# Normalising the tokens behind attention on ScalarE instead of VectorE

### Which function is being tuned?

```python
x = x + layernorm(attention(layernorm(x)))     # causal, 16 heads of 32, with biases
x = x + layernorm(ffn(layernorm(x)))           # silu(gate) * up, 2048 wide, then down
# layernorm(x) = (x - mean) / sqrt(var + 1e-5), no weights
```

### What does the change do?

In both stages xn is made by ACT as x1 times rstd plus a bias, and DVE only makes the bias, minus mean times rstd. DVE waits for the previous tile's xn before it overwrites rstd. In ACT's order the new instruction stands behind the root of the turn and ahead of `extra` and of the next turn's `xt_hi`.

```diff
+        x1_shift = sem("x1_shift")
...
                     if t <= TT:
                         slots = range(0 if t < TT else 1, 2 if t else 1)
                         root((2 + 2 * b) * TT + min(2 * t + 1, 2 * TT), slots[0], len(slots))
+                    if 1 <= t <= TT:
+                        e1 = b * TT + t - 1
+                        act.wait_ge(x1_shift, e1 + 1)
+                        nc.scalar.activation(xn[:, e1 % 2, :], x1[:, e1 % 2, :], ACT.Identity, bias=shift[:, 1:2], scale=rstd[:, 1:2]).then_inc(xn_ready, 1)
                     extra(t)
...
                         vec.wait_ge(std_ready, 2 * TT + b * (TT + 1) + t + 1)
+                        vec.wait_ge(xn_ready, 2 * TT + b * TT + max(t - 1, 0))
                         step(nc.vector.reciprocal(rstd[:, slots], std[:, slots]))
                     if first:
                         centred(y[:, e % 2, :], y[:, e % 2, :], 0).then_inc(y_ready, 1)
                     if second:
-                        centred(xn[:, e1 % 2, :], x1[:, e1 % 2, :], 1).then_inc(xn_ready, 1)
+                        nc.vector.tensor_scalar(shift[:, 1:2], mv[:, 1, 0:1], rstd[:, 1:2], -1.0, ALU.mult, ALU.mult).then_inc(x1_shift, 1)
```

### Where does the old version spend its time?

One profiled execution on the slowest core, in us unless ns is written; L12 is line 12 of the kernel. 1 busy time (PEld: TensorE's weight loads), 2 busy tenths in 40 slices (PEclk: granted clock), 3 DMA queues, 4 the chain that ended last, 5 costly groups with the idle time before them and its releaser, 6 DMA issues.

```text
span 1045.4 us, 15785 instructions
## 1 busy us (share of the span) xinstructions
PE 985.0 (94%) x5584; PEld 759.8 (73%) x5584; DVE 691.4 (66%) x1327; ACT 406.6 (39%) x691; POOL 674.0 (64%) x445
## 2 busy tenths in 40 slices
PE   3888999999999999986979999999999999999997
PEld 2766766776777667753768888888888888888786
DVE  6675878877697778867676445655455877777622
ACT  4214555555115555545233222343323433333232
POOL 4203888799535888797245545579789768767253
PEclk9988999999999999999999999999999999999999
DMA  6321333323421333231333332333321322211143
GB/s 221 95 67 48 87 97 85 87 75 80 129 81 43 95 90 82 68 87 41 102 122 99 98 108 97 131 111 114 110 97 61 114 77 79 82 61 60 40 132 131
DMA packets 50754, 96.30 MB, mean 92 GB/s; under 512 B 10624, under 2 KB 11136, under 8 KB 50432
## 3 DMA queue, kind: packets, MB, share of 16 engines
q1 hardware_dynamic: 50144, 95.20, 29.8%
q10 hardware_dynamic: 544, 0.26, 0.1%
HBM read 61.61 MB, written 8.39 MB: 67 GB/s over the span
## 4 chain that ended last, share of the span: by engine, by line
PE 78%; DVE 11%; POOL 4%; ACT 2%; issue 2%; DMA 2%; SPq 1%; ACTq 0%; POOLq 0%; DVEq 0%
PE ps L1550 19%; PE ps L1551 19%; PE ps L1552 19%; PE ps L1630 6%; PE ps L1606 6%; PE ps L1664 5%; DVE ps L1238 2%; PE ps L1678 1%; POOL p_sum L683 1%; DMA x_in<-x 1%; DVE p_sum L1201 1%; DVE xt_lo L1215 1%; PE ps L1638 1%; DVE stats L1376 1%; DVE stats L1381 1%
## 5 line engine op out<-in xcount | busy, mean ns | idle before, releaser
L1238 DVE CUSTOM_DVE_ANT_0 ps<-ps,mask_q 128x384 f32<-128x384 f32 (+7 forms) x256 | 190.0, 780 | 68.5 <-PE ps L1606 65.5
L1630 PE MATMUL ps<-q_stack,k_stack 98*128 98x512 f32 (+3 forms) x384 | 116.7, 381 | 10.1 <-ACT p_own L919 4.5
L699 POOL TENSOR_TENSOR gu_lo<-gu_raw,gu_hi 128x1024 fp32r<-128x1024 f32 x32 | 77.8, 2433 | 72.3 <-ACT gu_hi L998 72.1
L1606 PE MATMUL ps<-k_stack,q_stack 96*128 96x512 f32 (+3 forms) x384 | 109.6, 368 | 4.3 <-DVE m_full L1238 3.0
L1550 PE MATMUL ps<-xt_hi,gu_hi 128*128 128x512 f32 x288 | 112.9, 392 | 0.0
L1551 PE MATMUL ps<-xt_lo,gu_hi 128*128 128x512 f32 x288 | 112.5, 390 | 0.0
L1552 PE MATMUL ps<-xt_hi,gu_lo 128*128 128x512 f32 x288 | 112.3, 390 | 0.0
L1348 DVE TENSOR_TENSOR h<-ps,silu 128x512 f32<-128x512 f32 x30 | 20.7, 691 | 106.7 <-PE ps L1552 101.0
L1606 PEld LDWEIGHTS ps<-k_stack,q_stack 96*128 96x128 f32 x384 | 67.5, 194 | 31.9 <-DVE m_full L1238 15.2
L1630 PEld LDWEIGHTS ps<-q_stack,k_stack 98*128 98x128 f32 x384 | 62.6, 192 | 36.0 <-ACT p_own L919 9.5
L705 POOL TENSOR_TENSOR dn_lo<-dn_raw,dn_hi 128x512 fp32r<-128x512 f32 x48 | 74.0, 1542 | 20.0 <-ACT dn_hi L1005 20.0
(11 more groups left out here) (204 smaller groups left out, 2509.7 us busy)
## 6 DMA issues: line engine op xcount, KB each, us to landing
gu_raw<-gu_w SPq DMA_DIRECT2D x48, 512.0 KB, 3.5
dn_raw<-dn_w SPq DMA_DIRECT2D x48, 256.0 KB, 2.6
x_in<-x SPq DMA_DIRECT2D x32, 256.0 KB, 4.0
q_stack<-st_hi SPq DMA_DIRECT2D x128, 64.0 KB, 2.0
k_stack<-st_hi SPq DMA_DIRECT2D x128, 64.0 KB, 2.0
qk_raw<-qk_w SPq DMA_DIRECT2D x16, 256.0 KB, 3.0
q_stack<-st_lo SPq DMA_DIRECT2D x64, 64.0 KB, 2.0
k_stack<-st_lo SPq DMA_DIRECT2D x64, 64.0 KB, 2.0
```

Source lines behind the costliest of these rows:

```text
L699: nc.gpsimd.tensor_tensor(gu_lo[:, s], gu_raw[:, s], gu_hi[:, s].bitcast(F32), ALU.subtract).then_inc(gu_split, 1)
L1238: nc.vector.tensor_tensor_reduce(out=scores, in0=scores, in1=mask_q[:, SEQ - (t + 1) * P:], scale=1.0, scalar=MASKED, op0=ALU.add, op1=ALU ...
L1606: last = nc.tensor.matmul(bank[:, 0:width], q_stack[0:QK_ROWS, s, h, t * P:(t + 1) * P], k_stack[0:QK_ROWS, s, h, half * CH:half * CH + wi ...
L1630: last = nc.tensor.matmul(bank[:, at_col:at_col + n * P], k_stack[0:ROWS, s, h, kt * P:(kt + 1) * P], q_stack[0:ROWS, s, h, t * P:(t + n) ...
```

### What were the times without the change?

| what | value |
| --- | --- |
| median of the runs | 1045.89 us |
| the profiled execution: time, span | 1047.14 us, 1045.4 us |
| busy share of the span: PE, DVE, POOL, ACT | 94%, 66%, 64%, 39% |
| first stage, 278 to 314 us: PE, DVE, ACT, POOL busy | 33.95, 31.82, 6.82, 11.28 us of 36.00 |
| second stage, 519 to 552 us: PE, DVE, ACT, POOL busy | 27.40, 24.22, 11.58, 12.85 us of 33.00 |
| PE waits for the normalised tile in the first stage | 2.0 us in 2 waits |
| PE waits for the normalised tile in the second stage | 5.6 us in 3 waits |

### What was predicted before the run?

The prediction took the tail loop as bound by DVE, POOL's addition and ACT's in-order queue. First stage 3.2 us plus second stage 4.7 us made 7.9 us slower, so 1053.8 us; range 1050.0 to 1057.5.

### What happened to the run time?

Change in run time: +0.93%.

The changed kernel takes 1055.52 us, the median of 5 runs (1052.01 to 1057.31), beside 1045.42 us for the kernel before in 5 runs (1043.65 to 1046.32). The ratio is 1.0093, with a 95% interval of 1.0069 to 1.0117: some 9.7 us slower.

The account below looks back on a forecast made before the run.

Parts of the forecast that it names:

- DVE's freed time would be hidden behind POOL: In both attention tails, DVE's freed time, about 0.3 us per tile, mostly becomes waiting for POOL's addition.
- Half a microsecond per turn with a copy in the loop: xt_hi waits behind ACT's normalisation: 0.5 us per tile, six tiles in the first stage, four in the second.
- The tile that reaches its transposes later: In each stage the last transposes see their tile some 0.45 us later (0.20 + 0.80 against 0.54).
- ACT's copies for the first feed-forward chunks moving behind the normalisation: Second stage: parking copies and gu_hi delay xt_hi some 1.7 us in the fifth turn; one dn_hi copy about 0.6 us.
- the end of the first stage: First stage: 6 x 0.5 us, its last turns sized like the others, plus 0.45 for the last transposes.

### Why was the prediction right in direction and size, and which terms it left out?

The main cause of the measured 9.7 us is the place of ACT's new instruction in ACT's queue. It waits for a bias that DVE makes behind its normalisation of y, and the next turn's rounding copy, which DVE needs for the low part, stood behind it. With that copy moved ahead of it, and the normalisation left on ACT, the kernel took as long as the kernel before (ratio 0.9995, 0.9976 to 1.0014, against 1.0093); the same move without the change was worth nothing (0.9995). The forecast was 7.9 us, 3.2 in the first stage and 4.7 in the second, nearly all of it by this mechanism. Point by point:

- **That DVE's freed time would be hidden behind POOL** held in turns without a value projection. Before, POOL's addition and DVE's work beside it ended within 0.05 us of each other there. In the first stage's early turn with no copy in the loop the change won 0.17 us, less than the 0.3 us forecast, and it came from POOL's addition, which got about as much shorter, not from DVE's own time. A full turn with a value projection is ended by DVE's work instead: with the copy ahead of the normalisation one such turn fell from 4.77 to 4.44 us, by all that DVE got lighter (0.54 less 0.21 us).
- **Half a microsecond per turn with a copy in the loop** held in all turns but one: 0.43 to 0.53 us in the first stage, 0.45 and 0.46 us in the undisturbed turns of the second.
- **The tile that reaches its transposes later**, forecast at 0.45 us, measured 0.45 us for the last tile of the first stage (0.87 to 1.32 us from the reciprocal to the transposes), and some 0.52 us for the last of the second (from the last start of y's normalisation to the transposes 0.98 us more, less the 0.46 of a turn).
- **ACT's copies for the first feed-forward chunks moving behind the normalisation**: the two parking copies and `gu_hi`, forecast at 1.7 us for their turn, measured 1.75 us for the whole turn; the `dn_hi` copy, forecast at 0.6 us, measured 0.50 us (its turn's 0.96 less the 0.46 of an undisturbed one). With these the second stage grew by 4.60 us up to the last transposes, against 4.7 forecast.
- **What was sized too small: the end of the first stage.** The forecast took 0.5 us for each of six turns and nothing behind the last transposes. The last of these turns, in which DVE has no further y to add, grew by 1.25 us (from 3.45 to 4.70 us, from y's normalisation to the next reciprocal). Before, the low part and the value projection's addition ran there beside POOL's addition. Afterwards DVE was idle for 1.36 us until the copy behind ACT's normalisation was done, and both came behind it. The same wait of 1.36 us came once more behind the last bias, and from the last transposes to the next attention's first matmul it was 3.01 us instead of 2.63. So the first stage lost 4.30 us instead of 3.2: 0.17 us won early, 2.39 us lost in five turns, 1.25 in the last, 0.45 for the last tile and 0.38 behind it. PE's clock has a small part in this. In the changed kernel it stood at the lower level (granted clock 0.50) from 309.4 to 314.8 us, behind a wait of 3.42 us. With the change in the first stage alone the granted clock in the same stretch was 0.68, PE still had to wait for ACT's tile before the last transposes, and the stage was only 0.2 us shorter (34.29 against 34.50 us).
- **What was left out: PE's clock behind the second stage.** From the last transposes on PE works without a gap, so each product that takes 0.43 us at the lower level instead of 0.23 us at the upper adds to the time. The lower level lasted some 2.9 us there before and some 5.4 us after (granted clock 0.50 from 555.0 to 559.7 us, 0.92 in the mean from 559.7 to 566.0 us). From those transposes to DVE's first record behind the first down product it was 11.41 us instead of 10.28, 1.1 us more.

The two waits of 1.36 us at the end of the first stage, in the changed kernel's timeline:

```profile
314.63 0.69 DVE L1220 TENSOR_TENSOR xt_lo<-ps,xt_hi 128x512 fp32r<-128x512 f32 x1 [1.36 <-ACT xt_hi L874]
319.08 0.69 DVE L1220 TENSOR_TENSOR xt_lo<-ps,xt_hi 128x512 fp32r<-128x512 f32 x1 [1.36 <-ACT xt_hi L874]
```

By the trace the two stages and what follows the second lost 4.30, 4.60 and 1.13 us, together 10.0 us, beside 9.7 measured and 7.9 forecast.

The profiled execution grew by 6.4 us only, for reasons outside the two stages: it came to the first stage 1.8 us earlier and needed 1.6 us less behind the first down product, and in both places its granted clock was higher than in the profile of before (0.89 against 0.83 from 60 to 90 us; 1.00 from 988 to 1008 us against 0.91 from 980 to 1000 us).

What stays open is the exact share of the clock: the shares above are read from one execution of each kernel, no run held the clock fixed, and single runs of the changed kernel spread from 1052.01 us at a mean granted clock of 0.986 to 1057.31 us at 0.971.

### What carries over to other kernels?

An engine that is idle 60% of the time is still one queue: an instruction moved there brings its wait along, and everything behind it waits too. Before moving work to the idle engine, ask what stands behind the new place, who needs that, and whether it could have run during the wait; then put it ahead, which here undid the loss as far as the runs can tell (ratio 0.9995, 0.9976 to 1.0014). The wait costs most where the waiting engine has nothing else to do: 0.5 us in a turn with a next tile's work to fill it, 1.25 us in the first stage's last turn without. And taking work off an engine wins only where that engine, not a partner in the same loop, ends the turn.

### What did the runs show of the hardware that was not expected?

**DVE's normalisation held up POOL's addition.** Tile `firsts`, first stage, before and then after (ns min/median/max):

```profile
L736 POOL TENSOR_TENSOR firsts<-x_in,firsts x8: 1290/1469/1480, 282.2 to 312.8; 128x512 f32<-128x512 f32 x8
```

```profile
L737 POOL TENSOR_TENSOR firsts<-x_in,firsts x8: 1273/1292/1298, 280.4 to 313.3; 128x512 f32<-128x512 f32 x8
```

With DVE's normalisation of x1 beside it the addition took 1.47 us, without it 1.29 us; before, the stage's first addition, which had no such normalisation beside it, took 1.29 us too. The other way round, in the kernel with the copy moved ahead, one normalisation of y fell under a POOL subtraction and took 2.10 us instead of 0.55, until 0.29 us after POOL was done (timeline, second stage):

```profile
530.49 2.38 POOL L700 TENSOR_TENSOR gu_lo<-gu_raw,gu_hi 128x1024 fp32r<-128x1024 f32 x1 [1.54 <-ACT gu_hi L1003]
...
531.06 2.10 DVE L1206 TENSOR_SCALAR firsts<-firsts,mv,rstd 128x512 f32<-128x512 f32 x1
```

That turn took 5.61 us instead of 4.26. It is one of two places where this kernel's second stage is still longer than before (27.24 against 25.80 us up to the last transposes). The other is the last start of y's normalisation to the transposes, 5.46 instead of 4.24 us, where ACT's copy waited 1.89 us for PE, which had been at the lower level for part of 534.1 to 540.0 us (0.71 in the mean); the other turns got shorter. The Trainium skill, "SBUF — State Buffer", section "SBUF: two separate sides", says that GpSimd shares one pair of ports with DVE instructions that run in a two-port mode or read two inputs from SBUF, and that the pair is an exclusive lock: the one that starts first keeps it for the whole instruction. The traces agree with that, with the 2.10 us as the clearest case; that the normalisation runs in such a mode is not shown by any run here.

**The price of a normalisation on ACT.** With scale and bias read per partition it took 0.816 us, where the plain copy `xt_hi` of the same size, which reads PSUM, took 0.58 us. The Trainium skill, "ScalarE: Activation LUTs", section "What ACT_TABLE_LOAD costs", gives 186 ns, 0.833 ns per element and some 93 ns for each per-partition operand; for 512 elements and two operands this makes an estimate of 799 ns; the trace agrees, with 816 ns some 2% above it.

**PE's clock did not answer to a wait in the same way each time.** The fifth tile's transposes came behind a wait of 3.2 us both in the changed kernel and with the change in the second stage alone. In the first they ran at the upper level (granted clock 1.00 from 543.0 to 547.6 us), in the second at the lower (0.50 from 540.7 to 546.0 us). Up to the last transposes the stage was as long in both, 30.40 and 30.38 us:

```profile
541.68 0.66 PE L1571 MATMUL ps<-ident,p_sum 128*128 128x128 f32 x4 [3.21 <-ACT p_sum L974]
```

```profile
540.78 1.11 PE L1573 MATMUL ps<-ident,p_sum 128*128 128x128 f32 x4 [3.20 <-ACT p_sum L974]
```
